# Attention stage of a decoder layer: next x copied an iteration ahead, ScalarE ordered by single key tiles, small products at other steps

**Profile.** How to read it: one execution, slowest core, us unless ns; L and a number is a source line. 1 busy time by engine, 2 the same in 40 slices (tenths; PEclk the granted TensorE clock), 3 DMA queues, 4 the chain that set the end, 5 groups by cost and what they waited for, 6 DMA issues and landing times. The chain is left out here.

```text
span 2459.4 us, 47933 instructions
## 1 busy us (share of the span) xinstructions
PE 1944.4 (79%) x13883; PEld 1007.6 (41%) x13884; DVE 1849.3 (75%) x3955; ACT 1378.9 (56%) x2667; POOL 883.0 (36%) x1323
## 2 busy tenths in 40 slices
PE   3665666646888888888888988888888898884997
PEld 2554555532333333333343333333333333332665
DVE  6999999966768677686776767768677676775454
ACT  3544444422656566565665656657566566663544
POOL 3555555633323333233332333324233233331122
PEclk8878787766989899898998999989899899996998
DMA  6300000022213122131221312213122131222010
GB/s 244 140 1 0 0 0 1 0 37 37 36 21 49 30 32 35 21 49 30 32 35 21 49 29 31 37 21 49 30 32 35 21 49 30 32 35 58 23 29 20
DMA packets 72229, 89.76 MB, mean 36 GB/s; under 512 B 45631, under 2 KB 58444, under 8 KB 72190
## 3 DMA queue, kind: packets, MB, share of 16 engines
q1 hardware_dynamic: 69854, 84.95, 19.2%
q0 software_dynamic: 2336, 4.35, 0.6%
HBM read 19.16 MB, written 21.71 MB: 17 GB/s over the span
## 5 line engine op out<-in xcount | busy, mean ns | idle before, releaser
L1599 DVE TENSOR_REDUCE mx<-ps_m 128x1 f32<-128x400 f32 (+1 forms) x2094 | 1105.1, 569 | 412.5 <-PE ps_m L1414 365.0
L1549 ACT ACTIVATE pT<-ps_s 128x512 f32<-128x512 f32 (+1 forms) x1664 | 903.0, 595 | 517.4 <-PE ps_s L1458 501.1
L1426 PE MATMUL ps_o<-pT,V 128*32 128x256 f32 (+1 forms) x6672 | 567.5, 418 | 2.5 <-ACT oS L1523 2.1
L1414 PE MATMUL ps_m<-stack,qblk 64*128 64x400 f32 (+1 forms) x2094 | 437.7, 414 | 124.5 <-DVE mx L1599 109.5
L1458 PE MATMUL ps_s<-qblk,stack 64*128 64x512 f32 (+1 forms) x1664 | 413.1, 493 | 9.7 <-ACT pT L1549 8.0
L1414 PEld LDWEIGHTS ps_m<-stack,qblk 64*128 64x128 f32 x2094 | 211.2, 198 | 332.0 <-DVE mx L1599 305.2
L1286 POOL TENSOR_TENSOR qblk<-stack,own 128x1024 fp32r<-128x1024 f32 x68 | 128.9, 1896 | 502.2 <-DMA stack<-parts 502.2
L1458 PEld LDWEIGHTS ps_s<-qblk,stack 64*128 64x128 f32 (+1 forms) x1664 | 161.4, 191 | 246.7 <-ACT pT L1549 195.9
L1279 POOL TENSOR_TENSOR parts<-kq,unit_col 128x1601 fp32r<-128x1601 f32 (+1 forms) x32 | 55.4, 1732 | 507.5 <-ACT kq L1501 506.2
L1426 PEld LDWEIGHTS ps_o<-pT,V 128*32 128x32 f32 (+1 forms) x6672 | 139.7, 112 | 189.7 <-ACT pT L1549 106.5
L376 POOL TENSOR_TENSOR dB<-du,b_sb 128x1024 f32<-128x1024 f32 x56 | 172.9, 3088 | 73.1 <-ACT b_sb L574 64.9
(11 more groups left out here) (315 smaller groups left out, 2213.4 us busy)
## 6 DMA issues: line engine op xcount, KB each, us to landing
stack<-parts SPq DMA_DIRECT2D x272, 116.1 KB, 3.4
x_slots<-zero SPq DMA_DIRECT2D x32, 516.0 KB, 16.0
stack<-parts SPq DMA_DIRECT2D x136, 100.1 KB, 3.3
keys<-in_ctx_dram SPq DMA_DIRECT2D x18, 384.0 KB
w<-in_L_ffn_w_dram SPq DMA_DIRECT2D x8, 512.0 KB, 6.5
xt<-x_slots SPq DMA_DIRECT2D x40, 64.5 KB, 1.8
stack<-parts SPq DMA_DIRECT2D x136, 16.0 KB, 3.1
qblk<-negT SPq DMA_DIRECT2D x130, 2.0 KB
```

Of the source, the lines that this page charges most:

```text
L1414: pe.matmul(ps_m[:, m_buf(v), 0:cols], qblk[rows, g, head, P * tile:P * tile + P], stack[rows, g, k0:k0 + cols], start=True, stop=True).th ...
L1426: last = pe.matmul(ps_o[32 * h:32 * h + 32, g % 2, :], V[0:r, kt, HG * g + h, :], pT[0:r, s % (2 * PAIRED), h, :], start=(kt == 0), stop=( ...
L1549: act.activation(pT[0:r, step % (2 * PAIRED), 2 * i:2 * i + 2, :], ps_s[0:r, half % 3, :, :], ACT.Exp, scale=DK ** -0.5).then_inc(S["exps" ...
L1599: dve.reduce_max(mx[:, par, 2 * head + tile, quarter:quarter + 1], ps_m[:, m_buf(w), 0:QUARTER[quarter][1]], AX.X).then_inc(S["reduced"], 1)
```

**Timings so far.**

- time, median of 3: 2456.51 us (2455.6 to 2465.87)
- the profiled execution: 2463.26 us, span 2459.4 us
- TensorE matmul busy: 1944.4 us (79%)
- VectorE busy: 1849.3 us (75%)
- ScalarE busy: 1378.9 us (56%)
- GpSimd busy: 883.0 us (36%)
- scores `ps_s`, first to last start: 586.9 to 2221.2 us
- mean granted TensorE clock: 0.878

**Task.**

```python
qh = (q @ Wq + bq).reshape(B, LQ, HEADS, D_K).transpose(0, 2, 1, 3)
kh = (k @ Wk + bk).reshape(B, LKV, HEADS, D_K).transpose(0, 2, 1, 3)
vh = (v @ Wv + bv).reshape(B, LKV, HEADS, D_K).transpose(0, 2, 1, 3)
scores = jnp.einsum('bhqd,bhkd->bhqk', qh, kh) * scale
attn = jax.nn.softmax(scores, axis=-1)
out = jnp.einsum('bhqk,bhkd->bhqd', attn, vh)
concat = out.transpose(0, 2, 1, 3).reshape(B, LQ, D_MODEL)
return concat @ Wo + bo
...
x = _layernorm(x + _L0_xattn_ref(x, ctx_512, ctx_512, ...), axis=-1)
```

**Change tried.** The table `ROUNDS` gives other steps to most small products. `attended` is now asked per step: the value products of a step come two steps later, and those of the first key tile of a group are made together with the second. ScalarE drains the small product of an even step after that step's exponentials, not after those of the following one. GpSimd copies x for the iteration after the next once the `turn` round has read the buffer, in place of at the start of an iteration.

```diff
--- before.py
+++ after.py
@@ -1006,10 +1006,10 @@
 
 FIRST_ROUNDS = ([("ctx", c) for c in range(4)] + [("x", 0)] + [("k", c) for c in range(4)] + [("q", 0)]
                 + [("v", c) for c in range(4)] + [("max", 0)])
-ROUNDS = {2: ("norm", 3), 4: ("concat", 0), 5: ("out", 0), 6: ("x", 0), 7: ("q", 0), 8: ("ctx", 0), 9: ("max", 1),
-          10: ("ctx", 1), 11: ("ctx", 2), 12: ("ctx", 3), 14: ("k", 0), 15: ("k", 1), 16: ("norm", 0), 17: ("k", 2),
-          18: ("k", 3), 20: ("v", 0), 21: ("v", 1), 22: ("max", 2), 24: ("v", 2), 25: ("v", 3), 28: ("norm", 1), 33: ("turn", 0),
-          35: ("max", 3), 38: ("logit", 0), 43: ("norm", 2), 44: ("rank", 0), 48: ("max", 4)}
+ROUNDS = {3: ("norm", 3), 5: ("concat", 0), 7: ("out", 0), 8: ("x", 0), 9: ("max", 1), 10: ("q", 0), 11: ("ctx", 0),
+          12: ("ctx", 1), 13: ("ctx", 2), 14: ("ctx", 3), 15: ("k", 0), 16: ("norm", 0), 17: ("k", 1), 18: ("k", 2), 19: ("k", 3),
+          20: ("v", 0), 21: ("v", 1), 22: ("max", 2), 23: ("v", 2), 24: ("v", 3), 29: ("norm", 1), 33: ("turn", 0),
+          35: ("max", 3), 38: ("logit", 0), 43: ("norm", 2), 45: ("rank", 0), 48: ("max", 4)}
 CHOOSE_AT, SLOT_AT = 38, 44
 ORDER = [ROUNDS[s] for s in sorted(ROUNDS)]
 
@@ -1034,13 +1034,13 @@
 PAIRED = 2
 
 
-def attended(t):
-
-
-    due = [2 * t - 2, 2 * t - 1]
-    if due[1] % KT == 0 and due[1] > 0:
-        due = due[:1]
-    if due[0] % KT == 1 and due[0] > 1:
+def attended(s):
+
+
+    due = [s - 2]
+    if due[0] % KT == 0:
+        due = []
+    elif due[0] % KT == 1:
         due = [due[0] - 1] + due
     return due
 
@@ -1248,7 +1248,7 @@
             pool.wait_ge(S["small_done"], 1)
 
             def copy_x(n, count):
-                src = X[:, PAD:PAD + 2, :] if isinstance(n, int) else X[:, bass.ds(n * 2 + PAD, 2), :]
+                src = X[:, PAD + 2 * n:PAD + 2 * n + 2, :] if isinstance(n, int) else X[:, bass.ds(n * 2 + PAD, 2), :]
                 pool.tensor_tensor(out=xs[:, :, :], in0=src, in1=unit_col[:, 0:1].unsqueeze(2).to_broadcast([P, 2, D]),
                                    op=ALU.mult).then_inc(S["xs_ready"], 1)
                 pool.wait_ge(S["xs_ready"], count)
@@ -1299,6 +1299,8 @@
 
             split_keys(0)
             copy_x(0, 1)
+            pool.wait_ge(S["bank_full"], first_round("x", 0))
+            copy_x(1, 2)
             pool.wait_ge(S["set_done"], 1)
             pool.wait_ge(S["bank_free"], first_round("v", 3))
             for g in range(G4):
@@ -1307,7 +1309,6 @@
                 spread_v(g, KT * (g + 1))
             with nc.Fori(0, NB, engines=[mybir.EngineType.Pool], hint_back_edge=True) as b:
                 pool.wait_ge(S["bank_full"], b * len(ORDER) + len(FIRST_ROUNDS))
-                copy_x((b + 1) % NB, b * 2 + 2)
                 split_keys(b + 1)
                 for g in range(G4):
                     pool.wait_ge(stack_in[g], b * 128 + 128)
@@ -1327,6 +1328,8 @@
                         pool.wait_ge(S["xsc_ready"], b + 1)
                         pool.sem_inc(S["sending"], 1)
                         send_rows(pool, pre)
+                        pool.wait_ge(S["bank_full"], round_of(b, "turn", 0))
+                        copy_x((b + 2) % NB, b * 2 + 4)
                     pool.wait_ge(stack_in[g], b * 128 + 256)
                     pool.wait_ge(S["scores"], b * HALVES + 2 * KT * (g + 1))
                     spread_q(g, b * 4 + g + 5)
@@ -1461,8 +1464,7 @@
                             units(w, b)
                         if step == 2 * t:
                             pair_rounds(2 * t, b)
-                        due = attended(t)
-                        for old in due[:1] if step == 2 * t else due[1:]:
+                        for old in attended(step):
                             if old < 0:
                                 attend(b - 1, G4 - 1, KT + old)
                             else:
@@ -1471,7 +1473,7 @@
                             for w in todo[2:-2:2]:
                                 units(w, b)
                     pair_rounds(2 * t + 1, b)
-            for step in attended(0):
+            for step in range(-PAIRED, 0):
                 attend(NB - 1, G4 - 1, KT + step)
             for kind, n in ORDER[:3]:
                 bank_round(kind, n, round_of(NB, kind, n), NB)
@@ -1538,23 +1540,24 @@
                     drain(kind, n, round_of(b, kind, n), b)
 
             with nc.Fori(0, NB, engines=[mybir.EngineType.Activation], hint_back_edge=True) as b:
-                for t in range(STEPS // 2):
-                    for half in range(4 * t, 4 * t + 4):
-                        step, i = half // 2, half % 2
-                        kt = step % KT
-                        r = P if kt < KT - 1 else KR
-                        if i == 0:
-                            act.wait_ge(S["pv"], pv_done(b, step - 2 * PAIRED))
+                for step in range(STEPS):
+                    kt = step % KT
+                    r = P if kt < KT - 1 else KR
+                    act.wait_ge(S["pv"], pv_done(b, step - 2 * PAIRED))
+                    for half in (2 * step, 2 * step + 1):
+                        i = half % 2
                         act.wait_ge(S["scores"], b * HALVES + half + 1)
                         act.activation(pT[0:r, step % (2 * PAIRED), 2 * i:2 * i + 2, :], ps_s[0:r, half % 3, :, :], ACT.Exp,
                                        scale=DK ** -0.5).then_inc(S["exps"], 1)
-                    pair_drain(2 * t, b)
-                    for step in attended(t):
-                        if step % KT == KT - 1:
-                            copy_o(b, step // KT)
-                    if t == END_AT // 2 + 2:
+                    if step % 2 == 0:
+                        pair_drain(step, b)
+                    for old in attended(step):
+                        if old % KT == KT - 1:
+                            copy_o(b, old // KT)
+                    if step % 2 == 1:
+                        pair_drain(step, b)
+                    if step == END_AT + 5:
                         root(b)
-                    pair_drain(2 * t + 1, b)
             copy_o(NB, -1)
             for kind, n in ORDER[:3]:
                 drain(kind, n, round_of(NB, kind, n), NB)
```

**Predicted.** The prediction took TensorE to set the pace of the attention stage, busy 1122 of 1300 us. Waits 50 us plus clock 52 minus VectorE's charge 15 gave 87 us less: 2369 us, between 2315 and 2425.

**Outcome.** The edit saved 4.1% of the run time.

The kernel after takes 2354.41 us (median of 3, 2350.57 to 2373.04) against 2456.51 us before: 0.9593 of the time, 95% interval 0.9507 to 0.968. All ratios here are to the kernel before, timed on the same chip as the run in question, and use fast runs alone. That kernel's median was 2456.5 us beside the kernel after, 2469.5 us beside the first four experiments and 2468.1 us beside the last two, so between those three groups a ratio is safer than a difference in us. The profiled execution of the kernel after has a span of 2346.1 us in place of 2459.4, 113 us less.

What follows compares the result with a forecast made beforehand.

Steps and rivals of the forecast that it cites:

- the first wait: TensorE's x transposes waiting once per iteration for GpSimd's copy, 23.8 us in 13 iterations; claimed to vanish.
- The waits of TensorE for the copy and for the key bank's draining: Attention stage, x transposes and key products: 57 us of waits in 16 iterations, of which 50 us counted as gained.
- The clock, low behind TensorE's waits: TensorE at the lower clock 16 us per iteration; never falling would return 104 us, half counted, 52 us.
- The charge for VectorE: Attention stage: a faster TensorE waits more often for VectorE's maxima, 75.3 us already; 15 us taken off the gain.
- The way to a slower kernel: ScalarE's earlier draining delays score pairs, clock stays low: 56 us lost, about 2510 us; slower by over 0.5% given 0.06.

Runs made afterwards that it cites:

- the first four experiments: Kernel before with the copy ahead alone, 0.9765; kernel after without the copy ahead, 0.937; kernel before with five throwaway products, 0.9819; kernel before with ScalarE's order alone, 0.9671.
- the last two: Kernel after with GpSimd's subtraction held until `xb` is formed, 0.9401; kernel before with the new table of steps alone, 0.9555.

**Why the prediction was right in its sum and not in all of its steps.**

2369 us was predicted, 2315 to 2425, and 2354.41 us measured. The main cause of the gain is that TensorE waits less for the small products and its clock, which falls behind such waits, is low for less of the time. The table of steps alone brings most of that: with the small products moved to the new steps and nothing else, their waits fell from 85.9 us in 1300 to 30.2 us in 1200, the mean granted clock rose from 0.92 to 0.99, and the kernel took 2351.87 us, 0.9555 of the time before. With ScalarE's and the value products' new order on top it took 2309.87 us, 0.937. The copy ahead, which completes the change, brought it back to 2354.41 us. So luck has a part in the forecast: without this loss, which was not foreseen, the time would have lain below its range.

- **"With the copy made an iteration ahead the first wait should vanish."** This is TensorE's wait at the x transposes for GpSimd's copy of x, and the step failed in what it credits to the copy. The wait did vanish (23.8 us in 1300 before, none after), and with the copy ahead alone, on the old steps, the kernel took 0.9765 of the time. But on the new steps the wait vanishes with the copy at its old place too, because the transposes moved from step 6 to step 8, and there the copy ahead costs 45 us: without it the change took 2309.87 us. Most of that is a collision. Without the copy in front, GpSimd's subtraction of the keys starts earlier against VectorE, in 9 of 17 cases just ahead of VectorE's sum `xb`, and `xb` takes 1.88 us (median) in place of 0.42. TensorE then waits 1.4 us for its maxima, and in the iteration shown its clock falls behind that. With the copy ahead kept and only the subtraction held until `xb` was formed, the kernel took 2319.34 us, 35 of the 45 us (0.9401 of the time before, against 0.937 without the copy ahead and 0.9593 for the whole change). The other 10 us lie within the intervals of these ratios, and what makes them up, if they are real, was not found.
- **The waits of TensorE for the copy and for the key bank's draining, counted as 50 us.** Too small by half. All waits of the small products made 85.9 us in 1300 us, or 12.7 iterations of 102.2 us, which is 6.75 us each; after, 5.4 us in 12.65 iterations, 0.43 each. 16 x 6.3 = 101 us. The prediction took only the two largest of eight; the whole change removes nearly all. With ScalarE's order alone, on the old steps, the kernel took 0.9671 of the time, or 81 us of 2456.5 less; that order and the steps each do a part, and their gains do not add up.
- **The clock, low behind TensorE's waits, counted as 52 us.** The mechanism held. With five throwaway products on TensorE put ahead of the wait for the copy in the kernel before, the value products behind it took 0.64 us in place of 1.08, and the kernel took 0.9819 of the time, 44 us less, with the data as late as before. The size: 0.16 of 102.2 us before and 0.06 of 94.9 us after were at the lower level, 16.4 and 5.7 us; the same products take 1.69 times as long there (1.08 against 0.64 us), so the difference of 10.7 us in 16 iterations, at 1 - 1/1.69, is about 70 us, an estimate. Two thirds of the low time came back, where half was assumed.
- **The charge for VectorE, which makes the row maxima that TensorE waits for, counted as 15 us.** Three times as large. The waits for the maxima, the exponentials and the drained output group grew from 83.1 us in 12.7 iterations to 120.7 us in 12.65, from 6.5 to 9.5 us each: 48 us in 16. Only a small part of it is the collision at `xb`: with the subtraction held back the wait for the maxima was still 100.0 us in 1200, against 106.8 with the collision.
- The sum by these sizes is 101 + 70 - 48 = 123 us, against a span that is 113 us shorter; the clock is only given to two digits. The forecast of 87 us less came close to the measured 102 because its misses partly cancel: the waits were too small by 51 us and the clock by 18, the charge by 33. That is luck too.
- **The way to a slower kernel**, ScalarE delaying seven score pairs by 0.5 us per iteration, was seen only in small: TensorE's wait for the exponentials went from 6.0 to 13.9 us, 0.6 us per iteration or 10 us in 16, not 56.

The Trainium skill, in "TensorE: Matmul & The Clock Gate", section "A second HAM failure mode: psum-queue depth-cycling", says that many short idle stretches between groups of products can make TensorE's clock swing between its two levels, and that this costs throughput. The trace agrees in part: in the kernel before, the clock swings in every iteration between 800 and 2100 us, as with the stretch at half speed around the 1.86 us of idleness at the x transposes. But many short stretches alone did not do it here: in the change without the copy ahead TensorE waited 208 times for its maxima from 800 to 2000 us, 0.8 us at most and 100.5 us together, and the mean clock was 1.00.

**What to carry to other kernels.**

When engines share one bank for small products, look at where each product stands in its consumer's order before moving data ahead: here two steps more of distance took away the wait that an earlier copy was meant for, and on these steps the earlier copy was a loss. An engine that gets free earlier starts its next work earlier, so ask which of its operations will now lie beside which of the others; an operation that grows in the trace from 0.42 to 1.88 us, at the same size, is a wait that no list of waits shows. And a short wait of TensorE is worth more than its length, since the work behind it can run at half speed.

**What the runs showed of the hardware.**

- The sum `xb` on VectorE, with both operands in SBUF, did not get done while GpSimd ran its product or its subtraction of the keys. In the kernel after, `xb` took 1.88 to 2.00 us when it started 0.10 to 0.23 us behind GpSimd's subtraction of 1.82 us, and with the copy ahead alone 1.1 to 1.3 us when it started 0.8 to 1.0 us behind it. With the moved steps alone it took 0.86 to 1.01 us when it started 0.73 to 0.89 us behind GpSimd's product of 1.47 us. In all of these it ended 0.28 us behind the end of GpSimd's operation, as if it waited for that. The maxima, which VectorE reads from PSUM, took a mean of 569 ns before and after. The Trainium skill, in "SBUF — State Buffer", section "Who interferes with whom", states it as a lock: an operation of VectorE with two inputs in SBUF contends with one of GpSimd that reads SBUF, and the one that comes second blocks fully until the first is done. The trace agrees in every one of these numbers, and with GpSimd's subtraction held back `xb` took 0.424 to 0.426 us.
- The time at `xb` is counted as busy time of VectorE, not as a wait. Only the wait of TensorE behind it, 1.40 us for the maxima in the kernel after, shows in the lists.
- The lower clock does not follow every idle stretch. With the wait for the copy filled by throwaway products, a key product that had waited 1.57 us for ScalarE ran its pair in 0.73 us, the full pace, while in the kernel before a wait of the same length was followed by a pair that took 1.03 us (these two rows in this order). In the run with the throwaway products, too, the clock fell behind the same wait in another iteration: it was 0.50 from 1122.7 to 1129 us.

```profile
1219.15 0.73 PE L1382 MATMUL ps_x<-ctxT,w_kv 128*128 128x512 f32 x2 [1.57 <-ACT kq L1503]
```

```profile
1030.95 1.03 PE L1380 MATMUL ps_x<-ctxT,w_kv 128*128 128x512 f32 x2 [1.57 <-ACT kq L1501]
```
